# One hand-written order for the end of the third feed phase and the start of the masked attention behind it

## The diff under test

The three steps 40 to 42 leave the general loop on GpSimd, VectorE, ScalarE and TensorE. In their place each engine runs one function, `bridge`, with the work of the three steps in a written order; what is computed is the same. On TensorE the second product of each feed item comes right behind the next item's first product, the three new items are turned and projected behind the second products, then come the scores of item 43, with filler between, the turning of its maxima, and the first scores of item 44. On VectorE the row maxima stand behind the additions, normalisations and residuals. `fc2` no longer waits for the next item's turned maxima in a plain feed phase (kind "ffn"). The queue that issues the DMAs is not changed.

```diff
--- before.py
+++ after.py
@@ -335,6 +335,10 @@
 
         CONTEXT_AT = FIRST_FEED - 2
 
+
+        BRIDGE = next(it.n for it in ITEMS if it.kind == "ffn") + 1
+        BRIDGED = range(BRIDGE, BRIDGE + 3)
+
         def x_bank(it):
 
             return O_BANK if it.n in (1, 3) else A0
@@ -505,7 +509,23 @@
             add_row(ITEMS[2])
             add_row(ITEMS[3])
 
+            def bridge():
+                p, q, r = (item(BRIDGE + k) for k in (3, 4, 5))
+                root(p)
+                root(q)
+                low_parts(p)
+                root(r)
+                low_parts(q)
+                add_row(p)
+                add_row(q)
+                add_row(r)
+                low_parts(r)
+
             for n in STEPS:
+                if n in BRIDGED:
+                    if n == BRIDGE:
+                        bridge()
+                    continue
                 new = AFTER.get(n - 1)
                 for it in normalised_in(n):
                     root(it)
@@ -876,7 +896,41 @@
             row_max(b, 2)
             row_max(b, 3)
 
+            def bridge():
+                x, y, z = (item(BRIDGE + k) for k in (-1, 0, 1))
+                p, q, r = (item(BRIDGE + k) for k in (3, 4, 5))
+                finish(x)
+                for k in range(3):
+                    moments(p, k)
+                normalise(p)
+                finish(y)
+                for k in range(3):
+                    moments(q, k)
+                normalise(q)
+                residuals(p)
+                spread_v(p)
+                finish(z)
+                for k in range(3):
+                    moments(r, k)
+                normalise(r)
+                residuals(q)
+                spread_v(q)
+                row_max(p, 0)
+                row_max(p, 1)
+                residuals(r)
+                row_max(p, 2)
+                row_max(p, 3)
+                for k in range(4):
+                    split_maxima(p, k)
+                copy_maxima(p)
+                row_max(q, 0)
+                row_max(q, 1)
+
             for n in STEPS:
+                if n in BRIDGED:
+                    if n == BRIDGE:
+                        bridge()
+                    continue
                 cur, nxt, far, old = item(n), item(n + 1), item(n + 2), item(n - 1)
                 new, prev = AFTER.get(n - 1), AFTER.get(n - 2)
                 if kind_is(cur, "moe"):
@@ -1095,7 +1149,28 @@
             exps(a, 1)
             mid_parts(d)
 
+            def bridge():
+                x, y, z = (item(BRIDGE + k) for k in range(3))
+                p, q, r = (item(BRIDGE + k) for k in (3, 4, 5))
+                hidden(x, 0)
+                hidden(y, 0)
+                turned(p)
+                first_parts(p)
+                mid_parts(p)
+                turned(q)
+                hidden(z, 0)
+                first_parts(q)
+                mid_parts(q)
+                exps_table()
+                turned(r)
+                first_parts(r)
+                mid_parts(r)
+
             for n in STEPS:
+                if n in BRIDGED:
+                    if n == BRIDGE:
+                        bridge()
+                    continue
                 cur, nxt, new = item(n), item(n + 1), AFTER.get(n - 1)
                 if cur and cur.att:
                     for u in range(0 if n else 2, 4):
@@ -1341,7 +1416,8 @@
 
                 wait(pe, *at("y_read", it.n, e - 1 if it.kind == "moe" else 0))
                 wait(pe, *all_to("x_added", it.n - 1))
-                wait(pe, *all_to("mT_ready", it.n + 1))
+                if it.kind != "ffn":
+                    wait(pe, *all_to("mT_ready", it.n + 1))
                 for c in range(NC):
                     last = nc.tensor.matmul(bank[:, 2 * D:3 * D], pt(it.n, e % 4)[:, c, :], ff_w(it, col0 + c * D, D),
                                             start=c == 0, stop=c == NC - 1, skip_group_check=True)
@@ -1460,7 +1536,35 @@
             turned_scores(a, 2)
             keep_busy(6, O_BANK, 3 * S)
 
+            def bridge():
+                x, y, z = (item(BRIDGE + k) for k in range(3))
+                p, q, r = (item(BRIDGE + k) for k in (3, 4, 5))
+                start_ffn(y)
+                fc2(x, 0)
+                turn_x(p)
+                start_ffn(z)
+                project(p)
+                project_v(p)
+                fc2(y, 0)
+                turn_x(q)
+                project(q)
+                project_v(q)
+                fc2(z, 0)
+                turn_x(r)
+                project(r)
+                keep_busy(14, M_BANK, 3 * S)
+                scores(p, 0)
+                keep_busy(12, M_BANK, 3 * S)
+                scores(p, 2)
+                keep_busy(16, M_BANK, 3 * S)
+                turn_maxima(p)
+                scores(q, 0)
+
             for n in STEPS:
+                if n in BRIDGED:
+                    if n == BRIDGE:
+                        bridge()
+                    continue
                 cur, nxt, far, old = item(n), item(n + 1), item(n + 2), item(n - 1)
                 new, prev = AFTER.get(n - 1), AFTER.get(n - 2)
                 if n == FIRST_FEED + 1:
```

## The computation

```python
# layer 2, last part
x = _layernorm(tgt, n3_g, n3_b)
ff = jax.nn.relu(x @ ff_w1.T + ff_b1) @ ff_w2.T + ff_b2
return tgt + ff
# layer 3, first part (16 heads of 8, SCALE = 128 ** -0.5, causal)
h = _layer_norm(x, ln1_g, ln1_b)
q, k, v = h @ Wq, h @ Wk, h @ Wv
scores = jnp.einsum('bqhd,bkhd->bhqk', q, k) * SCALE
attn = jax.nn.softmax(jnp.where(mask, scores, -jnp.inf), axis=-1)
x = x + jnp.einsum('bhqk,bkhd->bqhd', attn, v).reshape(B, T, E) @ proj_w + proj_b
```

## The kernel as it stood

| | |
|---|---|
| time, median of 3 runs | 441.71 us (440.8 to 443.33) |
| profiled execution | 441.96 us, span 440.2 us on its slowest core (434.3 to 440.2 over the cores) |
| TensorE matmuls busy | 387.2 us (88%) |
| VectorE busy | 272.7 us (62%) |
| ScalarE busy | 210.4 us (48%) |
| GpSimd busy | 83.6 us (19%) |
| TensorE busy in 347 to 354, 354 to 361, 361 to 368 | 5.18, 4.47, 4.17 of 7 us |

### Its profile

One profiled execution on the slowest core, in us unless ns is written; L12 is line 12 of the kernel. 1 busy time (PEld: TensorE's weight loads), 2 busy tenths in 40 slices (PEclk: granted clock), 3 DMA queues, 4 the chain that ended last, 5 costly groups with the idle time before them and its releaser, 6 DMA issues.

```text
span 440.2 us, 15249 instructions; the slowest of 8 cores (434.3 to 440.2 us)
## 1 busy us (share of the span) xinstructions
PE 387.2 (88%) x5940; PEld 317.9 (72%) x5940; DVE 272.7 (62%) x966; ACT 210.4 (48%) x525; POOL 83.6 (19%) x164
## 2 busy tenths in 40 slices
PE   8889999787689999899999999688898877888897
PEld 7667777676566677679999999556677765666686
DVE  6668888545868888862642522678654444886732
ACT  6325554443435564356566556244443432444354
POOL 5322222202212221110000210112121222122110
PEclk9879999989979999999999999899898996999999
DMA  4543444202633445200000110112220021222100
GB/s 100 122 108 86 100 112 123 90 1 48 158 108 81 105 95 144 91 2 1 2 1 7 31 37 8 32 38 45 54 52 3 1 57 35 58 49 63 39 2 25
DMA packets 61634, 25.49 MB, mean 58 GB/s; under 512 B 50555, under 2 KB 57212, under 8 KB 61564
## 3 DMA queue, kind: packets, MB, share of 16 engines
q1 hardware_dynamic: 60732, 24.26, 22.4%
q10 hardware_dynamic: 832, 0.26, 0.3%
HBM read 10.08 MB, written 0.26 MB: 24 GB/s over the span
## 4 chain that ended last, share of the span: by engine, by line
issue 78%; POOL 15%; PE 3%; DMA 1%; DVE 1%; ACT 1%; ACTq 0%; POOLq 0%; SPq 0%; DVEq 0%
POOL RSTD L477 5%; POOL PARTS L488 5%; POOL XB L483 5%; DMA W<-weights 1%; PE OB L1346 1%; POOL GATE L521 1%; PE T L1333 0%; PE A L1196 0%; ACTq L320 0%; PE MB L1145 0%; PE MB L1323 0%; PE S L1246 0%; DVE XN L569 0%; ACT PT L1060 0%; DVE QK L660 0%
## 5 line engine op out<-in xcount | busy, mean ns | idle before, releaser
L618 DVE TENSOR_REDUCE NEGM<-S 128x4 f32<-128x308 f32 (+1 forms) x144 | 80.2, 574 | 10.8 <-PE S L1256 7.1
L477 POOL TENSOR_TENSOR RSTD<-VE,NHALF 128x1 f32<-128x1 f32 x55 | 30.1, 548 | 175.0 <-DVE VE L563 175.0
L1005 ACT ACTIVATE PTC<-T 77x512 f32<-77x512 f32 x72 | 40.6, 592 | 46.3 <-PE T L1276 45.0
L1005 ACT ACTIVATE PT<-T 128x512 f32<-128x512 f32 x72 | 40.2, 596 | 36.6 <-PE T L1291 19.0
L488 POOL TENSOR_TENSOR PARTS<-QK,PARTS 128x256 bf16<-128x256 f32 x36 | 24.1, 669 | 166.8 <-ACT PARTS L1047 166.8
L625 DVE RECIPROCAL REC<-OB 128x128 f32<-128x128 f32 x36 | 34.4, 956 | 31.3 <-PE OB L1313 31.3
L1012 ACT ACTIVATE XT<-A,COL 128x128 f32<-128x128 f32 x53 | 24.4, 461 | 43.8 <-PE A L1172 43.4
L1271 PE MATMUL T<-QKS 64*77 64x128 bf16 (+1 forms) x448 | 41.9, 224 | 2.9 <-ACT PTC L1005 2.0
L1060 ACT ACTIVATE PT<-T,COL 128x128 f32<-128x128 f32 x112 | 32.1, 370 | 21.1 <-PE T L1333 21.1
L1333 PE MATMUL T<-XT,W 128*128 128x128 f32 x304 | 40.2, 277 | 1.7 <-issue 1.3
L1276 PE MATMUL T<-MT,PICK 64*77 64x128 bf16 (+1 forms) x448 | 40.2, 219 | 0.0
(11 more groups left out here) (168 smaller groups left out, 722.1 us busy)
## 6 DMA issues: line engine op xcount, KB each, us to landing
QKS<-PARTS SPq DMA_DIRECT2D x212, 64.0 KB, 2.0
W<-weights SPq DMA_DIRECT2D x31, 256.0 KB, 3.3
X<-x SPq DMA_DIRECT2D x1, 320.0 KB, 3.8
ROW<-rows SPq DMA_DIRECT2D x1, 320.0 KB, 3.8
TILE<-tiles SPq DMA_DIRECT2D x1, 320.0 KB, 2.8
QKS<-PARTS ACTq DMA_DIRECT2D x4, 64.0 KB, 2.1
ROW<-rows SPq DMA_DIRECT2D x1, 256.0 KB, 2.9
out<-X SPq DMA_DIRECT2D x4, 64.0 KB, 1.6
```

Of the source, the lines that this page charges most:

```text
L477: nc.gpsimd.tensor_tensor(RSTD[:, p:p + 1], VE[:, p:p + 1], NHALF[:, :], ALU.pow).then_inc(sem["x_rstd"], 1)
L618: nc.vector.tensor_reduce(NEGM[:, it.n % 2, u % 2, u // 2:HH:2], S_BANK[u % 2][:, 0:4 * it.keys].rearrange("p (h k) -> p h k", h=4), AX.X, ...
L1005: nc.scalar.activation(probs(it)[0:it.keys, 4 * u:4 * u + 4, :].rearrange("p h s -> p (h s)"), T_BANK[u % 2][0:it.keys, :], ACT.Exp, scale ...
```

## Expected

It took the two stages as bound by waits at hand-overs between engines, not by any engine. 4.9 us kept, less 0.2 for a low clock, gave 437.0 us, between 434.8 and 440.0.

## On the chip

The edit saved 1.3% of the run time.

The changed kernel took 436.95 us (median of 4 runs, 434.84 to 438.31) against 441.81 us before, a ratio of 0.9874 with a 95% interval of 0.9849 to 0.99. Its profiled execution took 437.85 us, with a span of 436.1 us on its slowest core, core 1 (431.1 to 436.1 over the cores). Medians here are over all executions of a kernel; the ratios leave out those of 460 us and more, in which the cores of one die show a lower mean granted clock than those of the other, down to 0.81.

A forecast was written before the change was run, and what follows sets the result against it.

The forecast's parts named there:

- The main cause: TensorE, item 43: work between turned maxima and turned scores, 7.5 us, moves ahead of the maxima except item 44's first scores.
- The step on the start of the scores: Item 43's scores on TensorE: about 0.5 us later, behind the third item's first product and VectorE's normalisation of item 44.
- The gain of the stage: Masked attention's start: item 43's turned scores 5.6 us earlier, of which 4.9 us kept at item 44's third row maximum.
- The cost of the clock further on: Masked attention: a low clock reaching into it, 0.2 us taken off the gain.
- The strongest way to the slower side: Dense masked attention's start: ten us of matmuls at 0.54 to 0.72 clock and delayed copies leave 443.5 us; no separate chance.

## Looking back

### Why the prediction was right, and where its steps were not

The prediction was 437.0 us (434.8 to 440.0), and the changed kernel took 436.95. The total was right; two of its terms were mis-sized and cancelled, so that it fits to 0.1 us is luck. (Items 39 to 42 are the four batches in the third feed phase, items 43 to 46 the same batches in the masked attention behind it.)

**The main cause was named rightly and is shown.** The gain is that work which does not need item 43's row maxima no longer stands behind them on TensorE, with VectorE's order fitted to it. Before, item 43's turned maxima were followed on TensorE by item 45's turn, filler and projections, item 44's values and first scores, and item 42's second product, 7.5 us until its turned scores. The new order puts all but item 44's first scores ahead of item 43's scores or behind its turned ones, and the turned scores come 0.6 us after the maxima, 20.0 us after the stage's first product (item 39's, on each core) instead of 26.6. With item 45's turn and projections and item 42's second product put back behind the maxima, the kernel took 439.44 us; with VectorE's order of before as well (and GpSimd's), 441.91, against 442.39 for the kernel before (ratio 0.9992, interval 0.9975 to 1.0009). In time the two parts together are the whole gain within that interval, about half each. Within the stage they are 4.9 of its 5.9 us: item 44's turned maxima come after 25.34 us with the change, 27.19 and 30.24 with the parts put back, 31.22 before.

**The raised clock is not the cause.** The granted clock was 0.5 for 6.8 to 10.2 us in this stage before and 1.0 after. But with the three runs of filler taken out of the new order, it was 0.5 for 6.8 us again on all cores, the turned scores came after 19.9 us, and the kernel took 436.54 us. With filler alone in the old order it took 443.03 us, but there the clock still fell, so what the old order takes at full clock stays open.

**TensorE's early products need VectorE's early additions.** With nothing but the second products moved up on TensorE the kernel took 444.95 us: item 42's product waited 2.15 us for item 41's addition, which stood behind item 43's row maxima, and held up the turned maxima behind it by 3.2 us. Of its 2.7 us of loss, 1.1 stands at item 44's turned maxima; the other part came later, where the clock was 0.5 for 3.4 or 6.8 us on every core. With item 41's addition and item 45's normalisation ahead of the row maxima too, it took 440.06. VectorE's order without TensorE's was not run. The prediction did not name this dependence, and the change brings both, so it cost nothing.

**The step on the start of the scores had the right number and the wrong reason.** The prediction said that item 43's residuals come later behind the third item's first product and item 44's normalisation, and the scores by 0.5 us. They did come 0.5 us later (14.34 against 13.84 us). But item 43's low parts started at the same point, 9.2 us after the stage's first product in both traces (354.57 - 345.35 and 354.28 - 345.10), and without filler the scores were at 13.76: the 0.5 us is the end of the 14 filler matmuls ahead of them.

**The gain of the stage was mis-sized.** The prediction put the turned scores 5.6 us earlier and kept 4.9 us at item 44's third row maximum. Measured were 6.6 us, 6.1 at that row maximum and, at item 44's turned maxima, 5.9 (just ahead of these TensorE waits 1.04 us for VectorE's normalised rows of item 46 on the profiled core). It allowed 1.3 us from the turned maxima to the turned scores; with the clock at 1.0 that took 0.61, and 1.05 without the filler, with the clock at 0.5. It also put the turned maxima at 20.0 us after the stage's first product (365.3 - 345.35); they came at 19.4.

**The cost of the clock further on was mis-sized the other way.** The prediction took off 0.2 us for a low clock in the attention. The clock stayed at 1.0 through the masked attention but fell in the last cross-attention, on the profiled core from about 406 to 412 us of the span: 6.8 us at 0.5 on five of eight cores, 3.4 on one. From item 44's turned maxima to the end those five took 65.5 to 65.7 us, against 63.3 to 63.4 on the two cores without it and on all cores before. So 5.9 us became 3.7 on them and stayed whole on the other two; the medians differ by 4.9. The strongest way to the slower side had ten microseconds of low clock right behind the filler, where the masked attention begins, and late copies, for 6.5 us of loss in all (443.5 against 437.0). The low clock did come back, but 34 to 41 us later, for 6.8 us, and cost 2.2.

The Trainium skill, "TensorE: Matmul & The Clock Gate", section "Terms", puts the penalty of a throttled stretch at about its time x (1 - K/N), which gives an estimate of 3.4 us for 6.8 us at half clock. The traces here show 2.2 us where TensorE is nearly always busy and, in the new order's own stage, where it waits for VectorE, 1.1 us from item 43's scores to item 44's turned maxima (12.15 against 11.00, without and with filler). Counted from the stage's first product it is 0.6 (25.91 against 25.34), as the filler itself puts the scores off by 0.5. The measurement decides: in these two stretches the cost is less than the rule's.

### What to carry to other kernels

Where an engine works in program order, look at what stands between a chain's last input and its next link, and move whatever does not need that input into an earlier wait; do the same on every engine that feeds the moved work, or its hand-over becomes the new wait (the second products moved up on TensorE left the kernel 0.6% slower with VectorE's old order and 0.5% faster with its new one). A low clock in a stretch need not cost much (1.1 us for 6.8 us at half clock in the new order, where the filler against it delayed the scores by 0.5): ask whether the engine sets the pace there before paying for filler. Compare cores from a common mark in the program: here a low clock that moved elsewhere took back 2.2 of 5.9 us on five cores.

### What was not expected of the hardware

Filler did not keep the clock up in the old order: with 56 more zero matmuls in this stage the granted clock still went to 0.5 on every core. It fell in the last cross-attention of the changed kernel on six of eight cores, although TensorE was busy for 5.55 of the 6 us ahead of it on the profiled core; before the change the same code ran there at 1.0 on every core. Why it falls there now isn't settled by these runs; without the filler in the new order it did so on one core only.

In these traces the granted clock is 0.50 or 1.00; windows of 1 us show values between only where it changes. This agrees with the Trainium skill, "TensorE: Matmul & The Clock Gate", section "What's actually happening", by which the array runs at 1.2 or 2.4 GHz.
